# Interleaving the ends of the rounds of a graph network kernel

### What does this kernel compute?

```python
def _L0_gnn_ref(h, e, src, dst, cond, U_W, U_b, Wih, Whh, bih, bhh):      # 3 rounds
    for k in range(U_W.shape[0]):
        x = jnp.concatenate([h[dst], h[src], e, cond_e], axis=-1)
        msg = x @ U_W[k].T + U_b[k]
        agg = jax.ops.segment_sum(msg, dst, num_segments=n_nodes)
        h = gru_cell(agg, h, Wih[k], Whh[k], bih[k], bhh[k])
    return h
...
    w = norm * jnp.exp(-lam * dt)                    # _L1_gnn_ref
    h_new = jax.ops.segment_sum(h[src] * w[:, None], dst, num_segments=h.shape[0])
...
h = jnp.maximum(_layernorm(x, axis=-1), 0.0)         # x: 3125 nodes x 128, 100,000 edges
x = x + _L0_gnn_ref(h, edge_attr_64, src, dst, ...)
h = jnp.maximum(_layernorm(x, axis=-1), 0.0)
x = x + _L1_gnn_ref(h, src, dst, edge_weight, edge_weight_n2, L1_gnn_decay_lam)
```

### What was edited?

In every round the loop now ends one half earlier, and the last half is written out. Batches 0 to 2 of h (12 tiles) are turned between the messages and gates of the last two halves, and split (or, after the third round, added to x and normalised) there. The first two products of the next stage are cut into rows of tiles: four tiles of the first stand between the last two gates, the rest behind them, alternating with the turning of batches 3 to 6 and with the second product. Before the last stage the statistics are taken twice, of 12 tiles and of 13. Batches 0 to 3, and 5, are turned into bank 7, batches 4 and 6 into bank 2. The weight blocks of the last stage change buffers, so that the first loads two products earlier; those from the third on still load when the product two before them is done. One batch of the output is turned in the middle of the last product. In the diff, `more` marks the rounds after which another round follows.

```diff
-        TURN_BANK = (7, 2, 7, 2, 7, 2, 7)
-        EARLY_TURNS = 5
+        TURN_BANK = (7, 7, 7, 7, 2, 7, 2)
+
+        TURN_PREV = (None, 0, 1, 2, None, 3, 4)
+
+        ETURN = 3
+        ETILE = 4 * ETURN
+        STEP = 4
...
             def load_w(j):
+
                 if j < 2:
-                    sp.wait_ge(prod_done, 2 * NHALF)
+                    sp.wait_ge(prod_done, 2 * NHALF - (2 if j == 0 else 0))
                 else:
                     sp.wait_ge(final_done, j - 1)
-                sp.dma_start(strmW[j % 2].rearrange("p b s d -> p b (s d)"),
+                sp.dma_start(strmW[(j + 1) % 2].rearrange("p b s d -> p b (s d)"),
...
+                    product_out(J + NHALF - 1)
+
+                if more:
+                    first_part(k, 0)
+                    second_part(k, 0)
+                    message_out(J + NHALF - 2)
+                    first_part(k, 1)
+                    second_part(k, 1)
+                    gates_rz(J + NHALF - 3)
+                    first_part(k, 2)
+                    gates_n(J + NHALF - 3)
+                    second_part(k, 2)
+                    message_out(J + NHALF - 1)
+                else:
+                    message_out(J + NHALF - 2)
+                    deviations(2, 0, ETILE)
+                    gates_rz(J + NHALF - 3)
+                    gates_n(J + NHALF - 3)
+                    message_out(J + NHALF - 1)
+                    norm_apply(2, h2, 0, ETILE // 2)
+                gates_rz(J + NHALF - 2)
+                gates_n(J + NHALF - 2)
+                if not more:
+                    norm_apply(2, h2, ETILE // 2, ETILE)
+                gates_rz(J + NHALF - 1)
+                gates_n(J + NHALF - 1)
+                if more:
+                    for b in range(ETURN, NTB):
+                        first_part(k, b)
+                        second_part(k, b)
+                else:
+                    deviations(3, ETILE, HI)
+                    norm_apply(3, h2, ETILE, HI)
             for j in range(NHALF):
                 act.wait_ge(final_done, j + 1)
...
+                j = NHALF - 1
+                times_degree(j, J + j)
+
+                if more:
+                    for b in range(2):
+                        rest_of(k, b)
+                        third_part(k, b)
+                    update_cand(j - 2, J + j - 2)
+                    rest_of(k, 2)
+                    update_h(j - 2, J + j - 2)
+                    third_part(k, 2)
+                else:
+                    dve.wait_ge(x_back, 32)
+                    add_x(0)
+                    add_x(1)
+                    batch_stats(0)
+                    add_x(2)
+                    batch_stats(1)
+                    link(batch_stats(2))
+                    norm_stats(0, ETILE)
+                    norm_scale(2, 0, ETILE)
+                    update_cand(j - 2, J + j - 2)
+                    update_h(j - 2, J + j - 2)
+                for j in range(NHALF - 2, NHALF):
+                    update_cand(j, J + j)
+                    update_h(j, J + j)
+                if more:
+                    for b in range(ETURN, NTB):
+                        rest_of(k, b)
+                        third_part(k, b)
+                    weights(k + 1)
+                else:
+                    add_x(ETURN)
+                    for b in range(ETURN, NTB - 1):
+                        add_x(b + 1)
+                        batch_stats(b)
+                    link(batch_stats(NTB - 1))
+                    norm_stats(ETILE, HI)
+                    norm_scale(3, ETILE, HI)
...
-            def turn_h(k, b0, b1):
-                for b in range(b0, b1):
-                    t0, n = batch(b)
-                    halves = min(-(-(t0 + n) * P // HALF), NHALF)
-                    pe.wait_ge(h_ready, k * NHALF + halves + AHEAD)
-                    if b >= 2:
-                        if k < ROUNDS - 1:
-                            pe.wait_ge(rest_ready, NTB * k + b)
-                        else:
-                            pe.wait_ge(t_out, NTB + b - 1)
-                    for t in range(n):
-                        last = nc.tensor.transpose(bank[TURN_BANK[b]][:, t * P:(t + 1) * P],
-                                                   hT[:, (t0 + t) * P:(t0 + t + 1) * P], ident[:, :])
-                    last.then_inc(t_done, 1)
+            def turn_h(k, b):
+                t0, n = batch(b)
+                halves = min(-(-(t0 + n) * P // HALF), NHALF)
+                pe.wait_ge(h_ready, k * NHALF + halves + AHEAD)
+                if TURN_PREV[b] is not None:
+                    if k < ROUNDS - 1:
+                        pe.wait_ge(rest_ready, NTB * k + TURN_PREV[b] + 2)
+                    else:
+                        pe.wait_ge(t_out, NTB + TURN_PREV[b] + 1)
+                elif TURN_BANK[b] == 2:
+                    pe.wait_ge(agg_ready, (k + 1) * NHALF)
+                for t in range(n):
+                    last = nc.tensor.transpose(bank[TURN_BANK[b]][:, t * P:(t + 1) * P],
+                                               hT[:, (t0 + t) * P:(t0 + t + 1) * P], ident[:, :])
+                last.then_inc(t_done, 1)
 
             def turn_weights(k):
                 pe.wait_ge(w_prep, k + 1)
@@ -1438,42 +1524,73 @@
                     if n % 3 == 2:
                         last.then_inc(w_turned, 1)
 
+            def final_product(j, s0=0, s1=HI):
+                if s0 == 0:
+                    pe.wait_ge(w_half_in[j % 2], 16 * (j // 2 + 1))
+                    if j >= 2:
+                        pe.wait_ge(final_out, j - 1)
+                for s in range(s0, s1):
+                    if j < 2:
+                        pe.wait_ge(norm_ready, HI + s + 1)
+                    last = nc.tensor.matmul(psP[j % 2][:, 0:HALF], h2[:, s, :], strmW[(j + 1) % 2][:, :, s, :],
+                                            start=s == 0, stop=s == HI - 1)
+                if s1 == HI:
+                    last.then_inc(final_done, 1)
+
+            def ahead(k, n, s0, s1):
+
+                if k < ROUNDS - 1:
+                    product((k + 1) * NHALF + n, s0, s1)
+                else:
+                    final_product(n, s0, s1)
+
             turn_weights(0)
             for k in range(ROUNDS):
-                J = k * NHALF
-                if k > 0:
-                    rows = NTB * (k - 1) + 1
-                    product(J, 0, 4 * EARLY_TURNS, rows)
-                    turn_h(k - 1, EARLY_TURNS, NTB)
-                    product(J, 4 * EARLY_TURNS, HI, rows)
-                    product(J + 1)
-                    turn_weights(k)
+                J, more = k * NHALF, k < ROUNDS - 1
                 pe.wait_ge(w_ready, 3 * (k + 1))
                 message(0, J)
-                for j in range(2, NHALF):
+                for j in range(2, NHALF - 1):
                     if k > 0:
                         product(J + j)
                     message(j - 1, J + j - 1)
                     gru(j - 2, J + j - 2)
-                message(NHALF - 1, J + NHALF - 1)
-                gru(NHALF - 2, J + NHALF - 2)
-                gru(NHALF - 1, J + NHALF - 1)
-                turn_h(k, 0, EARLY_TURNS if k < ROUNDS - 1 else NTB)
-
-            def final_product(j):
-                pe.wait_ge(w_half_in[j % 2], 16 * (j // 2 + 1))
-                if j >= 2:
-                    pe.wait_ge(final_out, j - 1)
-                for s in range(HI):
-                    if j == 0:
-                        pe.wait_ge(norm_ready, HI + s + 1)
-                    last = nc.tensor.matmul(psP[j % 2][:, 0:HALF], h2[:, s, :], strmW[j % 2][:, :, s, :],
-                                            start=s == 0, stop=s == HI - 1)
-                last.then_inc(final_done, 1)
+                j = NHALF - 1
+                if not more:
+                    turn_h(k, 0)
+                if k > 0:
+                    product(J + j)
+
+                turn_h(k, 0 if more else 1)
+                message(j - 1, J + j - 1)
+                turn_h(k, 1 if more else 2)
+                gru(j - 2, J + j - 2)
+                if more:
+                    turn_h(k, 2)
+                message(j, J + j)
+                gru(j - 1, J + j - 1)
+                ahead(k, 0, 0, STEP)
+                gru(j, J + j)
+                ahead(k, 0, STEP, ETILE)
+                for b in range(ETURN, ETURN + 2):
+                    turn_h(k, b)
+                ahead(k, 1, 0, STEP if not more else ETILE)
+                for b in range(ETURN + 2, NTB):
+                    turn_h(k, b)
+                if more:
+                    ahead(k, 0, ETILE, ETILE + 2 * STEP)
+                    ahead(k, 1, ETILE, ETILE + 2 * STEP)
+                    turn_weights(k + 1)
+                    ahead(k, 0, ETILE + 2 * STEP, HI)
+                    ahead(k, 1, ETILE + 2 * STEP, HI)
+                else:
+                    ahead(k, 1, STEP, ETILE)
+                    ahead(k, 0, ETILE, HI)
```

(109 more changed lines are left out.)

### What did one profiled run look like?

How to read it: one execution, slowest core, us unless ns; L and a number is a source line. 1 busy time by engine, 2 the same in 40 slices (tenths; PEclk the granted TensorE clock), 3 DMA queues, 4 the chain that set the end, 5 groups by cost and what they waited for, 6 DMA issues and landing times.

```text
span 977.5 us, 19833 instructions
## 1 busy us (share of the span) xinstructions
PE 847.4 (87%) x8468; PEld 576.7 (59%) x8469; DVE 449.0 (46%) x737; ACT 313.5 (32%) x684; POOL 24.6 (3%) x45
## 2 busy tenths in 40 slices
PE   0165899999699999899689999968999995999997
PEld 0065899999699899745344454534454453444453
DVE  3788899999599899015520111251011127000010
ACT  1464566656365566233310111140011112400000
POOL 4500000000000000000000000000000000000000
PEclk9987999999799999979899999979999997899999
DMA  5445699999789999890014334502435047088761
GB/s 148 129 89 138 204 306 290 294 294 305 225 244 304 300 281 299 274 371 1 1 55 182 119 140 171 185 0 78 159 119 184 0 156 316 2 318 336 289 259 42
DMA packets 162490, 185.84 MB, mean 190 GB/s; under 512 B 128767, under 2 KB 137911, under 8 KB 153301
## 3 DMA queue, kind: packets, MB, share of 16 engines
q1 hardware_dynamic: 155662, 160.46, 50.4%
q10 hardware_dynamic: 5588, 20.96, 5.5%
q0 software_dynamic: 1136, 2.99, 1.1%
HBM read 121.10 MB, written 63.30 MB: 189 GB/s over the span
## 4 chain that ended last, share of the span: by engine, by line
PE 81%; DVE 8%; ACT 4%; issue 2%; SPq 2%; DMA 2%; DVEq 0%; ACTq 0%
PE psum L1387 21%; PE psum L1470 14%; PE psum L1293 10%; PE psum L1249 7%; PE psum L1265 4%; PE psum L1250 4%; PE psum L1251 3%; PE psum L1410 3%; PE psum L1411 3%; PE psum L1400 2%; PE psum L1401 2%; PE psum L1414 2%; PE psum L1402 2%; PE psum L1413 2%; SPq L426 1%
## 5 line engine op out<-in xcount | busy, mean ns | idle before, releaser
L1387 PE MATMUL psum<-area,hp 128*128 128x450 f16 x1050 | 209.6, 360 | 5.3 <-DVE hp L1170 5.3
L1249 PE MATMUL psum<-area 128*128 128x150 bf16 x1050 | 169.8, 237 | 27.6 <-DVE area L968 22.3
L1387 PEld LDWEIGHTS psum<-area,hp 128*128 128x128 bf16 x1050 | 102.2, 98 | 113.0 <-issue 12.0
L1250 PE MATMUL psum<-area 128*128 128x75 bf16 x1050 | 163.7, 203 | 0.9 <-issue 0.9
L1251 PE MATMUL psum<-area 128*128 128x75 bf16 x1050 | 163.0, 200 | 0.0
L1470 PE MATMUL psum<-area,firstAgg 128*128 128x450 f32 x350 | 135.3, 547 | 6.2 <-ACT firstAgg L658 6.2
L968 DVE TENSOR_TENSOR area<-area 128x2280 bf16<-128x2280 bf16 x105 | 140.4, 1338 | 0.0
L700 ACT ACTIVATE area<-psum 128x450 f16<-128x450 f32 x175 | 96.1, 549 | 131.9 <-PE psum L1251 131.9
L1293 PE MATMUL psum<-area,hp 128*128 128x180 f16 (+1 forms) x1350 | 125.8, 240 | 2.8 <-issue 1.6
L1249 PEld LDWEIGHTS psum<-area 128*128 128x128 bf16 x1050 | 103.6, 99 | 33.0 <-DVE area L968 15.4
L1470 PEld LDWEIGHTS psum<-area,firstAgg 128*128 128x128 f32 x350 | 66.6, 191 | 73.8 <-issue 71.6
(11 more groups left out here) (178 smaller groups left out, 735.4 us busy)
## 6 DMA issues: line engine op xcount, KB each, us to landing
w_dram<-area SPq DMA_DIRECT2D x35, 1125.0 KB, 7.7
area<-c_dram SPq DMA_DIRECT2D x14, 2812.5 KB, 9.7
area<-w_dram SPq DMA_DIRECT2D x7, 5625.0 KB, 16.6
x_all<-in_edge_attr SPq DMA_DIRECT2D x105, 288.0 KB, 4.4
c_dram<-area ACTq DMA_DIRECT2D x35, 562.5 KB, 6.9
out<-x_all SPq DMA_DIRECT2D x6, 256.0 KB
rec_dram<-area SPq DMA_DIRECT2D x1, 1171.9 KB
x_all<-in_x SPq DMA_DIRECT2D x1, 832.0 KB
```

The costliest lines, as they stand in the source:

```text
L1249: nc.tensor.matmul(ps, lo, K[:, 0:2, :], start=True, stop=False)
L1250: nc.tensor.matmul(ps[:, 1, :], lo, K[:, 2, :], start=False, stop=False)
L1387: last = nc.tensor.matmul(psP[J % 2][:, 0:HALF], hp[q][:, s, :], strmC[n % 3][:, :, s, :], start=s == 0 and q == 0, stop=s == HI - 1 and q ...
```

### How long did it take before?

| | |
|---|---|
| median of 3 runs | 980.45 us (977.88 to 985.66) |
| the profiled execution's own time / its span | 979.6 us / 977.5 us |
| PE busy | 847.4 us, 87% of the span |
| DVE / ACT busy | 449.0 us (46%) / 313.5 us (32%) |
| chain that ended last, by engine | PE 81%, DVE 8%, ACT 4%, issue 2%, SP queue 2%, DMA 2% |
| rounds with their ends | about 424 to 832 us of the span |
| last products, output | about 833 us to the end |

### Did it help?

New time over old: 0.9593, so faster.

The changed kernel takes 941.37 us (median of 4 runs, 939.78 to 942.19) beside 979.16 us for the kernel before (4 runs), a ratio of 0.9593 with a 95% interval of 0.9553 to 0.9632.

What follows compares the result with a forecast made beforehand. TensorE was taken to bound the stretch. From 980.45 us, 37 us of waits and lower clock go and 14 come back, giving 957; less about 4 for tail and other waits, 953 us, between 944 and 964.

Steps and rivals of the forecast that it cites:

- ready work covers the waits: Round ends: turnings, splits and rows of the next product fill TensorE's waits while ScalarE and VectorE finish h; 31.0 us gained.
- the rival that saw 8 us of new waits at each end: Interleaved splits delay gates on ScalarE and VectorE; about 981 us, not faster; chance 0.05 for within 1%.
- two waits come back: After round 0 and in the last stage TensorE stands again; with lower clock and small waits, 14 us return.
- 4 us before the second turning of round 0: Turning needs batch 0's difference, queued on VectorE behind a whole update; one message covers part, some 4 us stay.
- 7 us before the third last product: Third weight block takes 16.6 us to load, the second product has 9.8 us left; TensorE stands about 7 us.
- the price of the lower clock: TensorE runs slower after standing; 2.6 us lost on six last products, estimated 6 us to gain over three ends.
- 2 us coming back: Last stage, after the wait for the third weight block: TensorE loses perhaps 2 us more at a lower clock.
- an estimate of 4 us with the tail: Shorter tail and shorter waits at gates and messages, left out of the profile rows, take off about 4 us.
- a microsecond of new small waits: Small waits of TensorE, place not named, counted as a microsecond within the 14 us that come back.

### Why was the prediction right in its course and wrong in its size?

- **The main cause.** The kernel became 38 us faster since ready work now stands where TensorE waited at the ends of the rounds: it seldom stands there, and seldom runs at half its clock behind a wait. Between the first message of round 0 and the end, TensorE's idle time fell by 26.9 us (43.6 to 16.7) and the busy time of the same work by 10.0 us (509.0 to 499.0); together these are the 37.0 us by which that stretch fell. Of the 10.0 us, some 7.8 are work at the lower clock. Some 2.6 are the ends of matmuls, 0.16 us each by their records, which lie under the next matmul unless TensorE waits (21 waits before, 5 after). And 0.8 us went the other way, as the first two messages of round 0 ran slower. The second round's stretch, from 169.72 to 151.98 us, shows it pure: 11.7 us of idle time and 6.0 us of busy time are gone, 4.8 of these slower work, and nothing came back. The first two round ends bring 26.5 us of the 37; with the third put back alone the kernel took 953.7 us, not 941.4.
- **Right: ready work covers the waits.** The forecast let batches of h whose nodes are long finished, and rows of the next product, stand where TensorE waited. No such wait is left at its old place, and the split steps delayed no gate: the rival that saw 8 us of new waits at each end did not come about.
- **Right: two waits come back.** It had 4 us before the second turning of round 0, where no product lies ahead of it, and 7 us before the third last product, whose block loads only when the first product is done. Measured: 3.9 and 6.2 us. That the first fits so well is in part luck: 5.1 us less a message of 2.3 are 2.8, and the multiplication that was to make 4 us of it takes 0.62 us on VectorE. With the third block's load left out (its product then uses the first block again) the last stage shrank by 9.06 us.
- **Wrong: the price of the lower clock, the term that was mis-sized most.** The forecast took the 2.6 us that the last products lost behind their wait, and made 6 us of it for three round ends, with 2 us coming back: 4 us net. By the rows of the trace 13.5 us of slow work stood at the three ends: turnings of 1.09 us instead of 0.63, six in the first two ends, and 2.2 us on those of the third; 60 product matmuls in 14.2 and 13.4 us instead of 11.7; in the second round another 90 in 19.1 instead of 17.4; and the 2.6 us. The granted clock was 0.50 there. 5.7 us came back (2.6 on gates and 0.5 on a turning in round 0, 2.65 on last products), so 7.8 us net were gained. The Trainium skill, in "TensorE: Matmul & The Clock Gate", Part 1, gives this clock two settings, 1.2 and 2.4 GHz; these traces agree, with 0.50 and 1.00 on either side of a change.
- **Also mis-sized: the waits.** Net of what returns, the forecast had 31 + 4 - 12 = 23 us. Measured were 26.9 us of idle time, 29.5 with the ends of the matmuls before a wait, which it did not count. It left waits at gates and messages to an estimate of 4 us with the tail, where 5.5 us of waits went, and allowed a microsecond of new small waits, of which none came. Tail and early load bring only 0.4 us together. So of the shortfall of about 10 us some 6.5 belong to waits with these ends, and 3.8 to slow work, less the 0.8 us of the first messages.
- **Shown by filling the waits.** With multiplications of constants in the waits of the kernel before, which stay as long, it took 973.5 us beside 980.6: more work, less time. With the same in the two waits left after the change it took 936.6 us instead of 941.4. In the kernel before, raising the clock alone thus gave 7.1 us by the runs and 9.3 by the traces (the first two messages of round 0 set apart, which were 2.8 us slower in that execution), of the 13.5 us; the rest, slow turnings above all, lay where TensorE would otherwise have waited for VectorE (turnings start 1.98 us apart either way), and was gained only as the waits went. Between the two filled kernels, both near full clock, the stretch from the first message of round 0 still falls from 546.2 to 511.4 us, by 32.9 without the first two messages, where the unfilled ones differ by 37.8. By this comparison the covered waits, with the slow work hidden in them, are worth 33 us, and the clock by itself 5.

### What carries over to other kernels?

A wait of TensorE in the chain is priced by its length and by the slow work behind it; read the latter from the rows after each wait, against the same instruction elsewhere, and count turnings and gates too. How much of the slow work sets the end is told by filling the wait with idle work: here 9.3 of 13.5 us. Where an engine waits at the seam of two stages, look for pieces of the next stage whose inputs are already finished, and place them in its program ahead of the wait. When two products are interleaved, check what their buffers' next loads are released by: here the second product's remaining 13 tiles were too short to cover a load of 16 us.

### What did the runs show that was not expected?

- The same wait does not always cost the same. In both of the first two round ends TensorE stood 2.67 us before the same 90 product matmuls; these took 17.44 us in the first, and 19.10 us in the second, where the granted clock was 0.50 over the next two microseconds.
- The one load that TensorE waited for took 15.9 us as its part of the chain in the changed kernel, and 17.3 us with that wait filled; filling and wait came to 7.7 us in place of 6.2, so filling gave back only 1.3 of the 2.65 us that the last products gained.
